# A mixture-of-experts stage in blocks of 128 slots instead of 256

**Trace summary.** How to read it: one execution, slowest core, us unless ns; L and a number is a source line. 1 busy time by engine, 2 the same in 40 slices (tenths; PEclk the granted TensorE clock), 3 DMA queues, 4 the chain that set the end, 5 groups by cost and what they waited for, 6 DMA issues and landing times.

```text
span 3663.6 us, 48299 instructions; the slowest of 8 cores (3492.6 to 3663.6 us)
## 1 busy us (share of the span) xinstructions
PE 2676.9 (73%) x17749; PEld 1473.2 (40%) x17749; DVE 736.7 (20%) x1683; ACT 951.1 (26%) x1331; POOL 624.4 (17%) x655
## 2 busy tenths in 40 slices
PE   0477576766767667576646459998999989999999
PEld 0233232332323233232312235555556555565555
DVE  3612315142141513315113300010000000100000
ACT  0042341424324142341421112212212122121221
POOL 3200000000000000000000143333333333333331
PEclk9877777777777777677767679999999999999999
DMA  9932978949598695968841401563416435610000
GB/s 182 109 47 29 109 79 98 111 62 109 63 113 94 80 109 65 109 71 105 91 121 78 147 25 64 180 211 108 161 41 204 167 118 197 218 47 14 3 1 1
DMA packets 141765, 360.82 MB, mean 98 GB/s; under 512 B 72510, under 2 KB 72766, under 8 KB 123112
## 3 DMA queue, kind: packets, MB, share of 16 engines
q0 software_dynamic: 131264, 319.03, 51.4%
q1 hardware_dynamic: 10280, 38.71, 3.1%
HBM read 750.17 MB, written 171.05 MB: 251 GB/s over the span
## 4 chain that ended last, share of the span: by engine, by line
PE 67%; DVE 10%; ACT 10%; issue 8%; DMA 2%; POOL 1%; another core or an unknown queue 1%; DVEq 1%; SPq 1%; ACTq 0%; POOLq 0%
PE p_ps L605 19%; PE p_ps L624 18%; ACT PBT L951 8%; PE S_ps L511 6%; PE CTXPS L525 5%; PE S_ps L513 5%; PE S_ps L464 3%; PE wo_ps L546 2%; DVE ctxh L754 2%; PE S_ps L452 2%; DVE BND L734 2%; PE PT_ps L533 2%; PE S_ps L492 1%; DVE recipc L750 1%; DVE BND L717 1%
## 5 line engine op out<-in xcount | busy, mean ns | idle before, releaser
L605 PE MATMUL p_ps<-XT,W 128*128 128x256 bf16 x5888 | 709.7, 283 | 112.8 <-ACT HID L975 61.8
L951 ACT ACTIVATE PBT<-S_ps,BND 128x1024 bf16<-128x1024 f32 x512 | 551.6, 1111 | 670.5 <-PE S_ps L513 668.2
L605 PEld LDWEIGHTS p_ps<-XT,W 128*128 128x128 bf16 x5888 | 554.6, 101 | 269.0 <-issue 141.6
L975 ACT ACTIVATE HID<-p_ps,b1x 128x256 bf16<-128x256 f32 x736 | 345.6, 473 | 1207.4 <-PE p_ps L605 1128.8
L624 PE MATMUL p_ps<-W,HID 128*128 128x512 bf16 x2944 | 658.6, 379 | 0.0
L511 PE MATMUL S_ps<-RT,identb 128*128 128x512 bf16 x1024 | 463.1, 452 | 199.9 <-DVE BND L742 126.3
L513 PE MATMUL S_ps<-QP,KP 128*128 128x512 bf16 x1024 | 457.5, 447 | 0.0
L624 PEld LDWEIGHTS p_ps<-W,HID 128*128 128x128 bf16 x2944 | 284.2, 98 | 344.2 <-issue 20.8
L511 PEld LDWEIGHTS S_ps<-RT,identb 128*128 128x128 bf16 x1024 | 110.4, 108 | 498.1 <-issue 449.9
L525 PE MATMUL CTXPS<-VTM,PBT 128*128 128x65 bf16 x4096 | 244.6, 225 | 57.2 <-ACT PBT L951 57.2
L911 DVE COPY XT<-t_ps 128x1024 bf16<-128x1024 bf16 x46 | 31.8, 692 | 1189.7 <-PE t_ps L585 1189.7
(11 more groups left out here) (142 smaller groups left out, 1371.8 us busy)
## 6 DMA issues: line engine op xcount, KB each, us to landing
w1b<-w POOLq DMA_DIRECT2D x8, 8192.0 KB, 84.7
w2b<-w POOLq DMA_DIRECT2D x8, 8192.0 KB, 160.7
RT<-rexp POOLq DMA_DIRECT2D x16, 1024.0 KB, 18.3
X<-x SPq DMA_DIRECT2D x4, 2048.0 KB, 21.5
W<-w1b SPq DMA_DIRECT2D x8, 1024.0 KB, 18.7
out<-X SPq DMA_DIRECT2D x16, 512.0 KB, 2.9
W<-w2b SPq DMA_DIRECT2D x8, 1024.0 KB
xn<-lntm SPq DMA_DIRECT2D x16, 256.0 KB, 2.1
```

What stands on the lines that cost most here:

```text
L605: m = e.matmul(p1_ps[n % 2][:, 0:BLK], W1[:, o:o + 128], XT[:, xo + dc * BLK:xo + (dc + 1) * BLK], start=(dc == 0), stop=(dc == NDC - 1))
L951: e.activation(PBT[:, kcp * 1024:(kcp + 1) * 1024], sreg[kcp % 2][:], AF.Exp, bias=BND[:, h:h + 1], scale=1.0).then_inc(S.s_exp, 1)
L975: e.activation(HID[:, fc * BLK:(fc + 1) * BLK], p1_ps[n % 2][:, 0:BLK], AF.Relu, bias=b1x[:, (b % 2) * 32 + fc:(b % 2) * 32 + fc + 1], sca ...
```

**Old kernel.**

- time, median of 3 runs: 3701.16 us (3658.94 to 3728.59)
- profiled execution, time: 3665.22 us
- its span, slowest core (core 3): 3663.6 us
- spans of cores 0 to 3: 3580.8, 3648.7, 3607.4, 3663.6 us
- spans of cores 4 to 7: 3492.6, 3501.3, 3498.9, 3501.1 us
- first product (L605), first to last start: 2145.0 to 3627.3 us
- second product (L624), first to last start: 2176.7 to 3656.5 us
- TensorE / ScalarE / VectorE / GpSimd busy: 73% / 26% / 20% / 17%
- TensorE idle before L605, of that until relu: 112.8 us, 61.8 us

**Task.**

```python
x = x + attention(layernorm(x))          # 16 heads of 64, relative bias, D = 1024
x = x + ffn(layernorm(x))

def ffn(x):                              # E = 8 experts, 1024 -> 4096 -> 1024, top 2
    probs = softmax(x @ gate_w.T)
    topk_probs, topk_idx = top_k(probs, 2)
    hidden  = relu(einsum('th,ehf->tef', x, w1) + b1)
    all_out = einsum('tef,efh->teh', hidden, w2) + b2
    return sum over the two chosen experts of all_out * topk_probs
```

**Modification.** Blocks hold 128 slots and there are 39 of them, so the tables for routing grow. Each block has one gather of tokens, one of rows and one scatter instead of two of each. Tokens are gathered two blocks ahead into three buffers, and a block's transposes stand in the middle of the first product of the block before. The first product writes to four PSUM banks in turn instead of two, the second to two instead of four. W1 and W2 are each moved in four pieces of 8192 columns, laid out contiguously in DRAM, instead of eight of 4096.

```diff
-BLK = 256
-NB = 23
-NST = NB * 2
+BLK = 128
+NB = 39
+NST = NB
+NPC = 4
...
-    XG = at("XG", [128, 2 * 1024], BF16, 152 * KB)
+    XG = at("XG", [128, 3 * 1024], BF16, 152 * KB)
...
-    p2_ps = [ps(st_4, f"p2_ps{i}", [128, 512], F32) for i in range(4)]
-    p1_ps = [ps(st_4, f"p1_ps{i}", [128, 512], F32) for i in range(2)]
+    p2_ps = [ps(st_4, f"p2_ps{i}", [128, 512], F32) for i in range(2)]
+    p1_ps = [ps(st_4, f"p1_ps{i}", [128, 512], F32) for i in range(4)]
...
-            e.dma_start(w1b_d[c * 1024:(c + 1) * 1024].rearrange("(p i) c -> p (i c)", i=8),
-                        w1_d[c * 128:(c + 1) * 128], max_dma_last_dim=8192).then_inc(w1c[c], 16)
+            e.dma_start(w1b_d[c * 512:(c + 1) * 512], w1_d[c * 512:(c + 1) * 512],
+                        max_dma_last_dim=8192).then_inc(w1c[c], 16)
...
         def load_piece(dst, src, landed, b, i):
 
-            col = b * 8 + i
+            col = b * NPC + i
             e.indirect_dma_start(
-                out=dst[:, i * 4096:(i + 1) * 4096], out_offset=None, in_=src,
+                out=dst[:, i * 8192:(i + 1) * 8192], out_offset=None, in_=src,
                 in_offset=bass.IndirectOffsetOnAxis(ap=widx[:, col:col + 1], axis=0),
                 bounds_check=last_row, oob_is_err=False).then_inc(landed[i], 16)
...
         for b in range(NB):
             nxt = b + 1 < NB
-            if nxt:
-                e.wait_ge(S.t_mm, 2 * (b + 1))
-                e.wait_ge(xg_in[0], 16 * (b + 1))
-                e.wait_ge(xg_in[1], 16 * (b + 1))
-                gather_tokens(b + 1)
+            if b + 2 < NB:
+                if b:
+                    e.wait_ge(S.t_mm, b)
+                    e.wait_ge(xg_in[(b + 2) % 3], 16 * ((b + 2) // 3))
+                gather_tokens(b + 2)
             if b:
                 scatter_rows(b - 1)
-            for i in range(8):
+            for i in range(NPC):
                 if nxt:
-                    e.wait_ge(S.p1_mm, 32 * b + 4 * (i + 1))
+                    e.wait_ge(S.p1_mm, 32 * b + 8 * (i + 1))
                     if b:
                         e.wait_ge(w1p[i], 16 * b)
                     load_piece(W1, w1b_d, w1p, b + 1, i)
-                if i == 3:
+                if i == 1:
                     if b:
-                        e.wait_ge(y_out[0], 16 * b)
-                        e.wait_ge(y_out[1], 16 * b)
+                        e.wait_ge(y_out[(b - 1) % 2], 16 * ((b - 1) // 2 + 1))
                     else:
                         e.wait_ge(S.x_out, 16 * NTS)
                     gather_rows(b)
             if nxt:
-                for i in range(8):
-                    if i < 7:
-                        e.wait_ge(S.p2_piece, 7 * b + i + 1)
-                    else:
-                        e.wait_ge(S.p2_mm, 4 * (b + 1))
+                for i in range(NPC):
+                    e.wait_ge(S.p2_piece, NPC * b + i + 1)
                     if b:
                         e.wait_ge(w2p[i], 16 * b)
                     load_piece(W2, w2b_d, w2p, b + 1, i)
...
             for fc in range(32):
                 n = 32 * b + fc
-                if b and fc % 4 == 0:
-                    e.wait_ge(w1p[fc // 4], 16 * b)
-                if n >= 2:
-                    e.wait_ge(S.relu, n - 1)
+                if b and fc % 8 == 0:
+                    e.wait_ge(w1p[fc // 8], 16 * b)
+                if n >= 4:
+                    e.wait_ge(S.relu, n - 3)
                 for dc in range(NDC):
-                    o = (fc // 4) * 4096 + dc * 512 + (fc % 4) * 128
-                    m = e.matmul(p1_ps[n % 2][:, 0:BLK], W1[:, o:o + 128],
+                    o = (fc // 8) * 8192 + dc * 1024 + (fc % 8) * 128
+                    m = e.matmul(p1_ps[n % 4][:, 0:BLK], W1[:, o:o + 128],
                                  XT[:, xo + dc * BLK:xo + (dc + 1) * BLK],
                                  start=(dc == 0), stop=(dc == NDC - 1))
                 m.then_inc(S.p1_mm, 1)
-            for i in range(8):
+                if fc == 16 and b + 1 < NB:
+                    token_transposes(b + 1)
+            for half in range(2):
                 if b:
-                    e.wait_ge(w2p[i], 16 * b)
-                elif i == 0:
-                    e.wait_ge(S.w2s, 128)
...
+                    e.wait_ge(S.y_ev, 2 * b - 1 + half)
+                e.matmul(p2_ps[half][:], bsel[:, b * 128:(b + 1) * 128],
+                         b2r[:, half * 512:(half + 1) * 512], start=True, stop=False)
+            for fc in range(32):
+                if fc % 8 == 0:
+                    if b:
+                        e.wait_ge(w2p[fc // 8], 16 * b)
+                    elif fc == 0:
+                        e.wait_ge(S.w2s, 16 * NPC)
+                e.wait_ge(S.relu, 32 * b + fc + 1)
+                for half in range(2):
+                    o = fc * 1024 + half * 512
+                    m = e.matmul(p2_ps[half][:], HID[:, fc * BLK:(fc + 1) * BLK], W2[:, o:o + 512],
+                                 start=False, stop=(fc == 31))
+                if fc % 8 == 7:
                     m.then_inc(S.p2_piece, 1)
...
             for fc in range(32):
                 n = 32 * b + fc
                 e.wait_ge(S.p1_mm, n + 1)
-                e.activation(HID[:, fc * BLK:(fc + 1) * BLK], p1_ps[n % 2][:, 0:BLK], AF.Relu,
+                if b and fc == 0:
+                    e.wait_ge(S.p2_piece, NPC * b)
+                e.activation(HID[:, fc * BLK:(fc + 1) * BLK], p1_ps[n % 4][:, 0:BLK], AF.Relu,
                              bias=b1x[:, (b % 2) * 32 + fc:(b % 2) * 32 + fc + 1],
                              scale=1.0).then_inc(S.relu, 1)
```

More of the change, by code:

```diff
@@ L37 @@
     "w1s", "w2s",
[L38 to L41, removed]
+    "w1p0", "w1p1", "w1p2", "w1p3", "w2p0", "w2p1", "w2p2", "w2p3",
+    "xg_in0", "xg_in1", "xg_in2", "xr_in0", "xr_in1", "y_out0", "y_out1",
+    "p1_mm", "relu", "t_mm", "t_cp", "b1_sel", "p2_piece", "y_ev",
 )
@@ L65, in build_program @@
     b2_d = nc.dram_tensor("b2_r", [E, D], F32, kind="ExternalInput").ap()
-    w1_d = nc.dram_tensor("w1", [E * 128, 8 * FF], F32, kind="ExternalInput").ap()
-    w2_d = nc.dram_tensor("w2", [E * 128, 32 * D], F32, kind="ExternalInput").ap()
+    w1_d = nc.dram_tensor("w1", [E * NPC * 128, 8192], F32, kind="ExternalInput").ap()
+    w2_d = nc.dram_tensor("w2", [E * NPC * 128, 8192], F32, kind="ExternalInput").ap()
     e24_d = nc.dram_tensor("e24", [24, 1], F32, kind="ExternalInput").ap()
@@ L70, in build_program @@
     out_d = nc.dram_tensor("out", [T, D], F32, kind="ExternalOutput").ap()
-    w1b_d = nc.dram_tensor("w1b", [E * 128 * 8, 4096], BF16).ap()
-    w2b_d = nc.dram_tensor("w2b", [E * 128 * 8, 4096], BF16).ap()
+    w1b_d = nc.dram_tensor("w1b", [E * NPC * 128, 8192], BF16).ap()
+    w2b_d = nc.dram_tensor("w2b", [E * NPC * 128, 8192], BF16).ap()
     xn_d = nc.dram_tensor("xn", [T, D], BF16).ap()
@@ L103, in build_program @@
     XR = at("XR", [128, 2 * 1024], F32, 144 * KB)
-    XG = at("XG", [128, 2 * 1024], BF16, 152 * KB)
+    XG = at("XG", [128, 3 * 1024], BF16, 152 * KB)
+    C16 = at("C16", [128, 128], F32, 136 * KB)
+    EBC = at("EBC", [128, NB * 8], F32, 137 * KB)
+    EB = at("EB", [128, NB], F32, 139 * KB)
+    CH = at("CH", [128, NB], F32, 139 * KB + 256)
     QP = at("QP", [128, 2048], BF16, 160 * KB)
@@ L118, in build_program @@
     XT = at("XT", [128, 2 * NDC * BLK], BF16, 160 * KB)
-    bsel = at("bsel", [24, NB * 128], BF16, 168 * KB)
+    bsel = at("bsel", [24, NB * 128], BF16, 166 * KB)
     LS = at("LS", [128, 128], F32, 180 * KB)
@@ L145, in build_program @@
     base = at("base", [128, 8], F32, 186 * KB + 576)
-    EBC = at("EBC", [128, NB * 8], F32, 186 * KB + 640)
-    EB = at("EB", [128, NB], F32, 187 * KB + 512)
-    CH = at("CH", [128, NB], F32, 187 * KB + 640)
     identb = at("identb", [128, 128], BF16, 192 * KB)
@@ L168, in build_program @@
     rev8 = at("rev8", [128, 128], F32, 204 * KB + 256)
[L169 to L173, removed]
+    thr = at("thr", [128, 128], F32, 204 * KB + 768)
+    le8 = at("le8", [128, 64], F32, 205 * KB + 256)
+    iob = at("iob", [128, NB], F32, 205 * KB + 512)
+    ioe = at("ioe", [128, 8], F32, 205 * KB + 672)
+    wrow = at("wrow", [128, NPC], F32, 206 * KB + 736)
     tok_i = at("tok_i", [128, 16], I32, 206 * KB + 768)
     TAB = at("TAB", [128, NST * 2], I32, 197 * KB)
-    widx = at("widx", [128, NB * 8], I32, 197 * KB + 512)
+    widx = at("widx", [128, NB * NPC], I32, 197 * KB + 512)
     EH = at("EH", [128, NB * 8], F32, 198 * KB + 512)
@@ L184, in build_program @@
     e24 = at("e24", [24, 1], F32, 206 * KB + 832)
-    e24b = at("e24b", [24, NB], F32, 206 * KB + 864)
+    e24b = at("e24b", [24, NB], F32, 205 * KB + 704)
     S = Sems(*[st_g.enter_context(nc.semaphore("s_" + name)) for name in SEMS])
@@ L192, in build_program @@
     w2c = (S.w2c0, S.w2c1, S.w2c2, S.w2c3, S.w2c4, S.w2c5, S.w2c6, S.w2c7)
-    w1p = (S.w1p0, S.w1p1, S.w1p2, S.w1p3, S.w1p4, S.w1p5, S.w1p6, S.w1p7)
```

(129 more changed lines are left out.)

4 lines of the change are left out of this document (2 added, 2 removed).

**Forecast.** TensorE in the expert stage, 1,511 us, was taken as the bound. 39 blocks of 30.8 us (1,200), 105 us idle and 20 us weights gave 1,325 us, 186 less, earlier stages unchanged: 3515 us, range 3430 to 3640.

**Outcome.** The kernel now needs 5.0% less time.

The changed kernel takes 3499.29 us, median of 10 runs (3479.79 to 3588.83); the kernel before, run beside it, had a median of 3703.14 us. In some runs of either kernel one half of the chip is granted a lower clock and the kernel takes longer (two of these ten); without such runs the ratio is 0.950, 95% interval 0.946 to 0.955. The profiled executions took 3665.22 us before and 3504.9 us after. The forecast was 3515 us, range 3430 to 3640.

A forecast was written before the change was run, and what follows sets the result against it.

The forecast's parts named there:

- fewer padded slots: Expert stage: 39 x 128 = 4992 slots computed instead of 5888, all blocks being run whether filled or not.
- The pace of narrow matmuls: Expert stage, first product: 128-column matmuls come every 0.056 us, weight loads hidden; a block takes 29.1 us before the factor.
- The way to a slower kernel: Expert stage: narrow matmuls held at the old 0.109 us, adding 530 us, ending near 4,050 us; slower given 0.06.
- Four banks absorb relu: First product: four banks absorb most of relu's stalls; relu at 0.47 us at most level with its matmuls' 0.45 us.
- Weights nearly fit over two blocks: Seven expert changes: 62 us to load 16.8 MB nearly fits in about 64 us; 20 us added, up to 150.
- The factor of 1.06: Expert stage: old block's 61 us without idle over 57.6 us at full clock; makes the new block 30.8 us.
- the 105 us of idle time: TensorE idle in the expert stage: short stalls grow with instructions, four banks absorb most of relu's; 105 us kept.

**Why the prediction was right, and which of its terms were not.**

**The main cause: fewer padded slots.** All blocks run whether filled or not, and 39 x 128 = 4992 slots replace 23 x 256 = 5888. On cores 4 to 7, where no relu starts late, a block took 58.4 us for 256 slots before and 29.2 us for 128 after, so 39 blocks cost 1139 us instead of 1343, 204 us less, of which 20 to 33 us are given back at expert changes. The run that settles it has the change with 46 blocks, the old number of slots: its stage took 1364 to 1379 us on those cores, where the kernel before took 1342 to 1344. On core 3, the slowest of the profiled execution, the stage took 1511.5 us before, 1552.0 with the change and 46 blocks, and 1346.1 with 39. So banks, look-ahead and larger pieces together gain nothing for a slot; banks and look-ahead let the narrow block cost no more than half the wide one. What the larger pieces do by themselves was not run.

**The pace of narrow matmuls: right.** The prediction took 0.056 us from eight transposes, to get a block of 29.1 us at full clock. In the changed kernel 120 matmuls of 128 columns, each with its own weight load, span 6.86 us, (6.86 - 0.22) / 119 = 0.056, and the block is 29.2 us. The way to a slower kernel, the old 0.109 us for each, did not come. The Trainium skill, "TensorE: Matmul & The Clock Gate", section "Wait — 56ns, not 53.3ns?", has 55.6 ns from start to start of back-to-back matmuls at 128 columns and 215.7 at 512, at full clock. The trace agrees, with 0.056 us here and (13.99 - 0.38) / 63 = 0.216 us for the 64 matmuls of a second product.

**Four banks absorb relu: right, and needed.** The prediction had a relu take no longer than its eight matmuls, and four banks absorb it. A relu measured 0.367 us, under the 0.45 us of the matmuls. With two banks instead of four a group took 0.61 us, the block 34.1 us and the stage 172 us more on undisturbed cores, 1339 and 1344 us, which is the whole gain there.

**Weights nearly fit over two blocks: right, a little small.** The prediction added 20 us for seven expert changes; without any reload the stage fell from 1170.9 to 1139.9 us on core 4, so 31.0 us, and 20 to 33 us over four cores. It did not name the tokens, which stand in the same queue: with the tokens gathered one block ahead instead of two, TensorE waited 24 us for them at an expert change, the stage took some 135 us more on undisturbed cores (of another chip), and the kernel's median was 3562 us.

**The factor of 1.06 and the 105 us of idle time: the sizes served, the reason was wrong.** The prediction read the slowest core as a clock somewhat under full plus short stalls that grow with the number of instructions. Four of the eight cores show neither: granted clock 0.98 to 1.00, blocks of 29.2 us. On the other four ScalarE starts relus about 1 us late up to three times a block, each time just after GpSimd has issued a gather or scatter by index, TensorE runs out of banks, and behind the longest of these pauses the granted clock falls to 0.50, the 1.2 GHz level, for about 3 us. Most of it goes with the row gathers and scatters: without the blocks' row gathers and scatters core 3's stage fell from 1346.1 to 1190.2 us, its clock rose from 0.95 to 1.00, and its waits for relu fell from 119.1 to 25.1 us, while cores 4 to 7 changed by 5 to 9 us. The token gather has a part too: without the row transfers it still costs core 3 1.0 us a block, and the block of the changed kernel that moves rows but gathers no tokens took 31.2 us with the clock at 1.00, against 34.3. Why these transfers delay ScalarE, and on one half of the chip only, was not found. The bytes moved are not it, as two blocks of padding, which moved 2 to 6 GB/s, took 34.4 and 34.5 us on core 3, and neither is the moving of weights, since without reloads the blocks there stayed at 32 to 34 us.

Core 3 was behind core 4 by 169 us before (1511.5 - 1342.5) and by 175 after (1346.1 - 1170.9), with 46 sets of a token gather, a row gather and a scatter of 128 rows each before and 39 after. So the loss hardly entered the difference, and a wrong reason gave a usable size: that is luck. That the kernel before loses its 169 us in the same way was not run. The stage was forecast at 1,325 us and took 1346.1 on core 3. Of the 21 us between them 4 are the block (29.2 for 29.1 us, 39 times), 11 the expert changes (31 as on core 4, for 20), and about 5 the late relus, 175 us where the factor (65 us) and the idle time (105 us) had 170.

**How near the total came: partly luck.** The forecast took 186 us off a median of 3701 us. The stage gave 165 us, and the profiled execution 160 us, but the medians of ten runs lie 204 us apart, 3703.14 and 3499.29. So 3515 came within 16 us of the measured median although the gain of the stage was 21 us too large.

**What to carry to other kernels.**

When every block runs filled or not, count the padded slots first: smaller blocks gain exactly what they leave out, as long as the time of a slot does not rise. Halving a block halves the time in which relu, token gather and weight reload must hide, so banks and look-ahead have to be deepened with it, and each can be priced by putting it back alone. Read an undisturbed core beside the slowest one before sizing a term by a mean factor: here half of the cores ran at the plain sum of their matmuls.

**What was not expected of the hardware.**

- Gathers and scatters by index are followed by relus about 1 us late on the four cores of one half of the chip and not on the other, even near the end of the stage, where the DMA engines moved 0 to 17 GB/s. With the row gathers and scatters left out core 3's stage was 156 us shorter. It was cores 0 to 3 in every profiled execution but one; that one was on another chip, and there it was cores 4 to 7.
- After pauses of 0.47 and 1.68 us with 8 matmuls between them, TensorE runs for about 3 us at a granted clock of 0.50, in which 12 or 13 matmuls of 128 columns start in 1 us instead of 22. A pause of 0.91 us later in the same block left the clock at 1.00. The Trainium skill, "TensorE: Matmul & The Clock Gate", section "What's actually happening", puts it that the default state is throttled and activity releases it, and by that the windows agree.
